# Ranks, placing and weighing of a routed group: from the start of a step to the middle of it

## The chip, the core and the metric

The kernel runs on one core of a Trainium2 chip. Its engines are PE (TensorE: matmuls, with PEld for the loads of weights), DVE (VectorE), ACT (ScalarE), POOL (GpSimd) and SP (SyncE, which only issues DMAs). Each works through its own queue in order and waits on semaphores. The metric is the time of one execution on the device in microseconds (us); less is better.

## What is computed

A small language-model block: the token embedding, attention with a residual, and a mixture of experts with one expert per token, with a residual. There are 32 sequences of 128 tokens, 256 channels, 16 heads and 8 experts. Cut to what matters:

```python
h = weight[x]
h = h + attention(layernorm(h))
xf = layernorm(h).reshape(N, D)
scores = softmax(xf @ wg)
top1 = argmax(scores)
combine_w = scores[top1]
rank = cumsum(one_hot(top1), axis=0)[top1] - 1
valid = rank < capacity
slot = where(valid, top1 * capacity + rank, trash)
buf[slot] = xf
y = gelu(buf @ W1 + b1) @ W2 + b2
h = h + where(valid, y[slot], 0) * combine_w
```

The rank of a token within its expert counts all tokens before it that went to the same expert, so the groups of tokens have to be ranked one after the other.

## The kernel before

The attention and routing phase works on 16 groups of two sequences (256 tokens). It is a software pipeline of 21 steps, `i` = 0 to 20, and each step has eight units, `s` = 0 to 7. In step `i`, group `i` has its queries, keys and values projected; group `i-1` (and `i-2` for a few units) its scores and their maxima; group `i-2` its shifted scores, their exponentials and masks; group `i-3` the product with the values; group `i-4` the end of attention, the output product and the router's logits; and group `i-5` is ranked and placed. The order on each engine is written out by hand in the function `step` of that engine: `scalar` (ACT), `tensor` (PE), `vector` (DVE), `gpsimd` (POOL), `sync` (SP). Semaphores alone tie the engines together. The expert phase follows; it starts by loading the rows that routing stored.

The names that matter:

- `scores(u)` on ACT (L531) takes the exponential of the shifted scores of a unit, which PE made at L721 in banks C0 and C1. POOL masks them (L473), and PE multiplies them with the values (L829, bank PV).
- `maxima(u)` on DVE (L915) reads the plain scores, L737, from banks S0 and S1. PE's L784 turns the maxima, ACT copies them negated into `nm` (L598).
- `values` on ACT (L541) copies the product with the values to `os`; PE turns it (L706), `divide` on DVE makes `on` from it (L936, L938), PE turns `on` (L627), ACT makes `oth` (L558), DVE `otl` (L922).
- The output product on PE is L685 with `oth` and `otl`: six matmuls into bank M1 for one sequence, then six into M2 for the other. DVE adds both to `h` (L973, after the wait on `pe_O`) and forms the logits `lg` (L979).
- `route` on DVE (L1004 to L1013) ends a step: it forms `dl`, the logits less their maximum, and `oh`, the one-hot choice.
- The ranks' product on PE (L806 to L810) is five matmuls of `oh` with a triangle and with ones, into columns of bank M2.
- `place` on DVE (L1027 to L1042) adds the running counts `base` to the ranks (`cn`), carries `base` on (L1030, semaphore `v_base`), sets tokens over capacity aside (`over`, `pl`, `pm`) and ends with `pos`, the slot number.
- ACT takes the exponentials `ex` of `dl` (L577), `weigh` on DVE sums and inverts them (L1018, L1020).
- `store_slots` on POOL (L409) writes a group's rows to their slots, in units 5 and 7 of step `i`, mostly for group `i-6`.

Banks M0, M1 and M2 are shared: M2 holds the keys' projection (unit 2), the turned maxima (unit 4), the second half of the output product (unit 5), the second sequence's values (unit 7) and the ranks. The waits on `v_base`, `a_nm`, `a_V` and others before these products keep one from writing over what another engine still reads.

Of the kernel before, what the change touches and what calls it, by code (L numbers as in the profile page):

```python
# [170 lines left out]
def attention_phase(nc, sb_in, sem, v):  # L171
# [17 lines left out]
    with ExitStack() as scope:  # L189
# [108 lines left out]
        def value_bank(b):  # L298

            return (bM1, bM2)[b]  # L300
# [203 lines left out]
        def scalar(act):  # L504
# [18 lines left out]
            def step(n, i):  # L523
                def scores(s):

                    g, u = shift_unit(n, i, s, C_LAG)
                    if g:

                        wait(act, pe_C, g.times(UNITS, u + 1))
                        wait(act, pe_PV, g.times(UNITS, u - 3))  # L530
                        act.activation(pt[u % 4][:, :, :], bC[u % 2][:, :].rearrange("p (j t) -> p j t", j=4),  # L531
                                       ACT.Exp, scale=SCALE).then_inc(a_exp, 1)

                def values(g, b):

                    if g:
                        if g.off == 0 and b == 0:
                            for ring in d_fixed:
                                act.wait_ge(ring, 32)
                        wait(act, pe_PV, g.times(UNITS, 4 * b + 4))  # L540
                        act.activation(osb[b][:, :, :], bPV[:, :].rearrange("p (a t) -> p a t", a=QUADS),  # L541
                                       ACT.Copy).then_inc(a_os, 1)

                def first_part(g, done, src, parts, stacked, first_done):

                    wait(act, done, g.times(1, 1))
                    before = g.back(1)
                    wait(act, stacked[before.slot], before.round(16 * TERMS, 16 * TERMS))
                    act.activation(parts[:, 0], src[:, :].rearrange("p (k t) -> p k t", k=KC), ACT.Copy
                                   ).then_inc(first_done, 1)  # L550

                def second_part(g, rest_done, parts, rest, second_done):
                    wait(act, rest_done, g.times(1, 1))
                    act.activation(parts[:, 1], rest[:, :, :], ACT.Copy).then_inc(second_done, 1)

                def from_bank(dst, src, done, g, signal):
                    wait(act, done, g.times(1, 1))
                    act.activation(dst[:, :, :], src[:, :].rearrange("p (k t) -> p k t", k=KC), ACT.Copy  # L558
                                   ).then_inc(signal, 1)

                def heads_of(g, b):

                    act.activation(va[g.slot][:, b, :, 0:DK], value_bank(b)[:, 0:D].rearrange("p (h d) -> p h d", d=DK),
                                   ACT.Copy)
                    act.activation(xg[:, GB * g.off + b, :], value_bank(b)[:, D:D + E], ACT.Copy).then_inc(a_V[b], 1)

                g0, g2, g3, g4, g5, nxt = (group(n, i - k) for k in (0, 2, 3, 4, 5, -1))

                if i == 0:
                    from_bank(xth[0], bM0, pe_T, g0, a_xth)  # L570
                    spread_rows()
                scores(0)
                if g5:
                    wait(act, v_dl, g5.times(1, 1))
                    wait(act, p_rs2, g5.times(1, 1))
                    for b in range(GB):
                        last = act.activation(ex[:, b, :], dl[:, b, :], ACT.Exp,  # L577
                                              scale=h[:, GB * g5.off + b, D + 2:D + 3])
                    last.then_inc(a_ex, 1)

                values(g4, 1)
                scores(1)
                if g0:
                    first_part(g0, pe_Q, bM0, qp, d_q, a_q1)
                scores(2)
                if g0:
                    second_part(g0, v_qr, qp, qr, a_q2)
                if g0:
                    first_part(g0, pe_K, bM2, kp, d_k, a_k1)
                scores(3)  # L590
                if g4:
                    from_bank(oth, bM1, pe_oT, g4, a_oth)
                if g0:
                    second_part(g0, v_kr, kp, kr, a_k2)
                scores(4)
                if g2:
                    wait(act, pe_mT, g2.times(1, 1))
                    act.activation(nm[g2.slot][:, :], bM2[0:GB * H, 0:S], ACT.Copy, scale=-1.0).then_inc(a_nm, 1)  # L598

                    hold(act, a_nm, g2.times(1, 1))  # L600
                    hold(act, pe_C, g2.back(RING - 1).times(UNITS))
                    act.dma_start(qs[g2.slot][KS_ROWS:KS_ROWS + 1, :, :].rearrange("p h (b t) -> p (h b) t", b=GB),
                                  nm[g2.slot][:, :]).then_inc(d_sh[g2.slot], 16)
                scores(5)
                values(g3, 0)
                scores(6)
                scores(7)
                if g0:

                    wait(act, pe_PV, g0.back(RING - 1).times(UNITS))  # L610
                    wait(act, pe_V, g0.times(GB, 1))
                    heads_of(g0, 0)
                if nxt:
                    from_bank(xth[nxt.off % 2], bM0, pe_T, nxt, a_xth)
                if g0:
                    wait(act, pe_V, g0.times(GB, 2))
                    heads_of(g0, 1)
# [3 lines left out]
        def tensor(pe):  # L621
# [87 lines left out]
            def step(n, i):  # L709
                for s in range(UNITS):  # L710
# [40 lines left out]
                    g = group(n, i)  # L751
                    if g and s == 2:
                        wait(pe, a_nm, g.back(3).times(1, 1))
                        wait(pe, v_base, g.back(5).times(1, 2))
                        wait(pe, a_V[1], g.times(1))
                        project(g, bM2, 1).then_inc(pe_K, 1)
                    if g and s == 7:
# [21 lines left out]
                    if g and s == 4:  # L779
                        wait(pe, v_mx, g.times(UNITS, UNITS))  # L780
                        wait(pe, a_k1, g.times(1, 3) if group(n, i) else NG)
                        wait(pe, v_kr, g.times(1, 3) if group(n, i) else NG)
                        wait(pe, v_base, g.back(3).times(1, 2))
                        pe.transpose(bM2[0:GB * H, 0:S], mx[g.slot][:, :, :].rearrange("p h b -> p (h b)"), identf[:, :]).then_inc(pe_mT, 1)  # L784
                    g = group(n, i - 4)
                    if g and s == 5:
                        wait(pe, a_oth, g.times(1, 1))
                        wait(pe, v_otl, g.times(1, 1))
                        wait(pe, a_nm, g.times(1, 3) if group(n, i - 2) else NG)
                        for b in range(GB):  # L790
                            last = passes(value_bank(b)[:, 0:D + E],
                                          [lambda k, t=t, b=b: t[:, k, b * S:(b + 1) * S] for t in (oth, otl)],
                                          [lambda k, w=w: w[3][:, k, :] for w in (wh, wl)])
                        last.then_inc(pe_O, 1)
                    g = group(n, i)
                    if g and s == 1:
                        wait(pe, a_xth, g.times(1, 1))
                        wait(pe, v_xtl, g.times(1, 1))
                        project(g, bM0, 0).then_inc(pe_Q, 1)
                    g = group(n, i - 5)  # L800
                    if g and s == 1:

                        wait(pe, v_oh, g.times(1, 1))
                        wait(pe, a_V[1], g.times(1, 5) if group(n, i - 1) else NG)
                        wait(pe, v_lg, g.times(1, 1))
                        pe.matmul(bM2[:, 0:E], trib[:, :], oh[:, 0, :], start=True, stop=True)  # L806
                        pe.matmul(bM2[:, E:2 * E], trib[:, :], oh[:, 1, :], start=True, stop=False)
                        pe.matmul(bM2[:, E:2 * E], onesb[:, :], oh[:, 0, :], start=False, stop=True)
                        pe.matmul(bM2[:, 2 * E:3 * E], onesb[:, :], oh[:, 0, :], start=True, stop=False)
                        pe.matmul(bM2[:, 2 * E:3 * E], onesb[:, :], oh[:, 1, :], start=False, stop=True  # L810
                                  ).then_inc(pe_rk, 1)
                    g = group(n, i - 3)
                    if g and s == 6:
                        wait(pe, a_q1, g.times(1, 4) if group(n, i) else NG)
# [21 lines left out]
        def vector(dve):  # L836
# [73 lines left out]
            def step(n, i):  # L910
# [34 lines left out]
                if i < 2:  # L945
                    stats1(nxt)
                maxima(0)
                if g5:
                    weigh(g5)
                maxima(1)  # L950
                if g5:
                    place(g5)
                if g0:
                    rest_of(g0, bM0, qp, qr, a_q1, p_q3, v_qr)
                maxima(2)
# [10 lines left out]
                if nxt and i > 1:  # L966
                    stats1(nxt)
                maxima(5)
                if g4:
                    wait(dve, pe_O, g4.times(1, 1))  # L970
                    for b in range(GB):
# [467 lines left out]
```

## Time and profile before

| | |
|---|---|
| median of three runs | 579.31 us (578.82 to 581.01) |
| profiled execution, its own time | 582.32 us |
| profiled execution, span | 580.5 us |
| busy PE / DVE / ACT / POOL | 541.6 / 451.4 / 328.8 / 260.1 us |
| mean granted clock of TensorE | 0.978 |

The span runs from the first to the last instruction of the profile. Busy times are sums over the span; an engine that is busy for less may still be the one that others wait for in a stretch. The granted clock is 1.00 at 2.4 GHz and half of that at 1.2 GHz; a mean below 1.00 over a stretch is a mixture of the two. The attention and routing phase fills a little over the first 312 us, the experts the rest.

### The profile page before, as it was taken

What the parts mean: (1) busy time and instruction counts of PE and PEld (TensorE: products, weight loads), DVE (VectorE), ACT (ScalarE), POOL (GpSimd) and SP (SyncE); (2) the same over time, 40 slices, a digit from 0 to 9 for tenths busy, and PEclk for the clock granted to TensorE, in tenths of its full rate; (3) what the DMA queues carried; (4) which work ended last, traced back from release to release, by engine and by line L of the source; (5) the groups of instructions that cost most, each with busy time, mean ns of one, the idle gap of its engine ahead of it and who ended that gap; (6) DMA issues with size and microseconds to landing.
All of it is one profiled execution on the core that took longest, in us unless ns stands there. A gap on an engine that the chain in (4) does not pass through costs nothing.

```text
span 580.5 us, 14316 instructions
## 1 busy us (share of the span) xinstructions
PE 541.6 (93%) x5179; PEld 465.2 (80%) x5179; DVE 451.4 (78%) x1212; ACT 328.8 (57%) x728; POOL 260.1 (45%) x346
## 2 busy tenths in 40 slices
PE   7887899999999999998789999999999999999991
PEld 4666677777878887775554799999999999999991
DVE  7355689999989999988646596969788787969660
ACT  3343665666666667665433683839292938475620
POOL 6656777777767677765553003030303021212121
PEclk9998999999999999999879999999999999999997
DMA  3889877665656666651111504333343425130000
GB/s 112 182 214 269 247 204 206 172 196 169 181 151 183 169 174 176 183 167 38 40 55 61 178 9 136 105 108 126 111 128 101 136 75 160 35 133 16 22 21 13
DMA packets 55349, 74.94 MB, mean 129 GB/s; under 512 B 8243, under 2 KB 47402, under 8 KB 54704
## 3 DMA queue, kind: packets, MB, share of 16 engines
q1 hardware_dynamic: 49264, 61.24, 36.6%
q0 software_dynamic: 5248, 12.66, 6.8%
q8 instruction: 42, 0.69, 0.5%
q10 hardware_dynamic: 768, 0.13, 0.1%
q14 instruction: 27, 0.22, 0.1%
HBM read 28.47 MB, written 19.10 MB: 82 GB/s over the span
## 4 chain that ended last, share of the span: by engine, by line
PE 50%; DVE 25%; issue 8%; DMA 5%; ACT 5%; POOL 3%; SPq 1%; POOLq 0%; ACTq 0%; DVEq 0%
PE M L685 13%; PE S L1283 6%; PE C L1283 6%; PE C L721 5%; PE PV L829 5%; PE PV L1304 5%; DVE wel L1315 4%; PE S L737 3%; DVE acc L1376 3%; DMA qs<-nm 3%; PE M L627 3%; DVE xne L1325 2%; DVE mx L915 2%; DVE xl L1338 2%; ACT hh L1216 2%
## 5 line engine op out<-in xcount | busy, mean ns | idle before, releaser
L1175 POOL DMA_INDIRECT out_dram<-ys,xs x40 | 39.6, 991 | 205.5 <-DVE ys L1358 182.8
L531 ACT ACTIVATE pt<-C 128x512 f32<-128x512 f32 x128 | 76.0, 595 | 55.4 <-PE C L721 46.3
L473 POOL TENSOR_SCALAR_AFFINE_SELECT pt<-pt 128x512 f32<-128x512 f32 x128 | 81.2, 642 | 39.8 <-ACT pt L531 38.8
L1391 DVE TENSOR_TENSOR hl<-gl,hh 128x258 fp32r<-128x258 f32 (+1 forms) x128 | 62.7, 492 | 34.7 <-ACT hh L1216 31.6
L915 DVE TENSOR_REDUCE mx<-S 128x4 f32<-128x512 f32 x128 | 86.6, 681 | 3.8 <-PE S L737 3.7
L1223 ACT ACTIVATE gl<-S,biases 128x384 f32<-128x384 f32 (+1 forms) x64 | 33.9, 531 | 53.7 <-PE S L1283 52.8
L1216 ACT ACTIVATE hh<-gl 128x258 fp32r<-128x258 f32 (+1 forms) x128 | 59.3, 470 | 0.0
L829 PE MATMUL PV<-pt,va 128*32 128x128 f32 x1024 | 54.9, 287 | 2.7 <-ACT os L541 1.2
L721 PE MATMUL C<-qs,ks 97*128 97x128 bf16 x512 | 51.8, 225 | 4.0 <-DMA qs<-nm 3.9
L1304 PE MATMUL PV<-weh,hh 128*128 128x256 f32 x192 | 54.8, 285 | 0.0
L1304 PE MATMUL PV<-weh,hl 128*128 128x256 f32 x192 | 53.9, 281 | 0.0
L1304 PE MATMUL PV<-wel,hh 128*128 128x256 f32 x192 | 53.7, 280 | 0.0
L721 PEld LDWEIGHTS C<-qs,ks 97*128 97x128 bf16 x512 | 29.6, 99 | 29.8 <-issue 23.9
L737 PE MATMUL S<-ks,qs 128*128 128x128 bf16 x512 | 49.4, 219 | 1.2 <-DVE mx L915 1.2
L1315 DVE TENSOR_TENSOR wel<-w_raw,weh 128x512 fp32r<-128x512 f32 x64 | 40.8, 682 | 0.7 <-ACT weh L1189 0.7
L1283 PE MATMUL S<-xh,weh 128*128 128x258 f32 (+1 forms) x128 | 40.2, 314 | 0.1
L1283 PE MATMUL C<-xh,weh 128*128 128x258 f32 (+1 forms) x128 | 39.8, 311 | 0.0
L1283 PE MATMUL S<-xl,weh 128*128 128x258 f32 (+1 forms) x128 | 39.8, 311 | 0.0
L1283 PE MATMUL S<-xh,wel 128*128 128x258 f32 (+1 forms) x128 | 39.8, 311 | 0.0
L1283 PE MATMUL C<-xl,weh 128*128 128x258 f32 (+1 forms) x128 | 39.7, 310 | 0.0
L1283 PE MATMUL C<-xh,wel 128*128 128x258 f32 (+1 forms) x128 | 39.7, 310 | 0.0
L685 PE MATMUL M<-xth,wh 128*128 128x256 f32 x128 | 38.5, 301 | 0.5 <-DVE xtl L922 0.3
(184 smaller groups left out, 1665.3 us busy)
## 6 DMA issues: line engine op xcount, KB each, us to landing
w_raw<-in_L_ffn_W_dram SPq DMA_DIRECT2D x32, 512.0 KB, 5.3
qs<-qp SPq DMA_DIRECT2D x96, 128.0 KB, 2.5
ks<-kp SPq DMA_DIRECT2D x96, 128.0 KB
rows_of_slots<-w_raw SPq DMA_DIRECT2D x6, 877.5 KB
xs<-rows_of_slots SPq DMA_DIRECT2D x7, 650.0 KB
out_dram<-h SPq DMA_DIRECT2D x16, 256.0 KB
ks<-os SPq DMA_DIRECT2D x4, 256.0 KB, 4.8
qs<-os SPq DMA_DIRECT2D x4, 256.0 KB, 5.6
```

Of the source, the lines that this page charges most:

```text
L473: pool.affine_select(out=buf[:, :, :], in_=buf[:, :, :], compare_op=ALU.is_ge, fill=0.0, base=0, pattern=[[0, 4], [1, S]], channel_multipl ...
L531: act.activation(pt[u % 4][:, :, :], bC[u % 2][:, :].rearrange("p (j t) -> p j t", j=4), ACT.Exp, scale=SCALE).then_inc(a_exp, 1)
L685: last = pe.matmul(dst, lhs[a](k), rhs[b](k), start=(m == 0), stop=(m == len(pairs) - 1))
L721: last = pe.matmul(bC[u % 2][:, j * S:(j + 1) * S], ks[g.slot][0:KS_ROWS + 1, hh, b * S:(b + 1) * S], qs[g.slot][0:KS_ROWS + 1, hh, b * S: ...
L737: last = pe.matmul(dst[:, j * S:(j + 1) * S], qs[g.slot][:, hh, b * S:(b + 1) * S], ks[g.slot][:, hh, b * S:(b + 1) * S], start=True, stop ...
L829: last = pe.matmul(bPV[32 * j:32 * j + 32, (u % QUADS) * S:(u % QUADS + 1) * S], va[g.slot][:, b, hh, :], pt[u % 4][:, j, :], start=True, ...
L915: dve.tensor_reduce(mx[g.slot][:, 4 * (u % QUADS):4 * (u % QUADS) + 4, u // QUADS], bS[u % 2][:, :].rearrange("p (j t) -> p j t", j=4), AX ...
L1216: act.activation(hh[:, f, at:to], gl[u % 4][:, 0:to - at], ACT.Copy).then_inc(a_hh, 1)
L1283: last = pe.matmul(up_bank[u % 4][:, 0:to - at], w1[a][:, k, f * P:(f + 1) * P], xt[b][:, k, at:to], start=(m == 0), stop=(m == len(terms) ...
L1304: last = pe.matmul(bank[:, 0:D], ht[b][:, c, j * P:(j + 1) * P], w2[a][:, c, :], start=(m == 0), stop=(m == len(terms) - 1))
L1315: dve.tensor_tensor(wl[q][:, c * PC:(c + 1) * PC], raw[q][:, c * PC:(c + 1) * PC], wh[q][:, c * PC:(c + 1) * PC].bitcast(F32), ALU.subtrac ...
L1391: dve.tensor_tensor(hl[:, f, at:to], gl[u % 4][:, 0:to - at], hh[:, f, at:to].bitcast(F32), ALU.subtract).then_inc(v_hl, 1)
```

## The change

In every step the ranks' product of group `i-5` moves on PE from the end of unit 1 to unit 5, between the shifted and plain scores of that unit and the output product of group `i-4`. Only the last group keeps unit 1, since its step has no output product. On DVE, weighing (after the first maxima) and placing (after the second) both move behind the maxima of unit 5, now placing first. On ACT the exponentials `ex` move from behind the first `scores` to behind the fourth, ahead of `nm`. The second half of the output product, which writes over the ranks in M2, gets a wait for `v_base` of that placing; the older waits on `v_base` are set to one group earlier.

```diff
@@ scalar, step
                 scores(0)
-                if g5:
-                    wait(act, v_dl, g5.times(1, 1))
-                    wait(act, p_rs2, g5.times(1, 1))
-                    for b in range(GB):
-                        last = act.activation(ex[:, b, :], dl[:, b, :], ACT.Exp,
-                                              scale=h[:, GB * g5.off + b, D + 2:D + 3])
-                    last.then_inc(a_ex, 1)
...
                     second_part(g0, v_kr, kp, kr, a_k2)
+                if g5:
...
+                    last.then_inc(a_ex, 1)
                 scores(4)
@@ tensor, step
-                        wait(pe, v_base, g.back(5).times(1, 2))
+                        wait(pe, v_base, g.back(6).times(1, 2))
...
-                        wait(pe, v_base, g.back(3).times(1, 2))
+                        wait(pe, v_base, g.back(4).times(1, 2))
...
+                    g = group(n, i - 5)
+                    if g and s == (5 if group(n, i - 4) else 1):
+
+                        wait(pe, v_oh, g.times(1, 1))
+                        wait(pe, v_lg, g.times(1, 1))
+                        wait(pe, a_V[1], g.times(1, 5) if group(n, i - 1) else NG)
+                        wait(pe, a_nm, g.times(1, 4) if group(n, i - 2) else NG)
+                        pe.matmul(bM2[:, 0:E], trib[:, :], oh[:, 0, :], start=True, stop=True)
...
                         for b in range(GB):
+                            if b == 1:
+                                wait(pe, v_base, g.times(1, 1))
                             last = passes(value_bank(b)[:, 0:D + E],
...
-                    if g and s == 1:
@@ vector, step
                 maxima(0)
-                if g5:
-                    weigh(g5)
                 maxima(1)
-                if g5:
-                    place(g5)
...
                 maxima(5)
+                if g5:
+                    place(g5)
+                    weigh(g5)
```

The order on PE in step 12 before, at the start of unit 5's output product (line, operation, what is written from what, shape, and the semaphores waited for):

```order
L737 MATMUL S1<-ks3,qs3 128x128 [waits v_mx]
L737 MATMUL S1<-ks3,qs3 128x128 x3
L685 MATMUL M1<-wh3,oth 128x264 [waits a_nm,v_otl,a_oth]
L685 MATMUL M1<-wl3,oth 128x264
L685 MATMUL M1<-wh3,otl 128x264
...
L685 MATMUL M2<-wh3,oth 128x264
L685 MATMUL M2<-wl3,oth 128x264
```

Both halves follow the scores at once, and nothing stands between M1 and M2. The same place on PE now (lines of the changed kernel):

```order
L736 MATMUL S1<-ks3,qs3 128x128 x3
L791 MATMUL M2<-oh,trib 128x8 [waits a_V1,a_nm,v_lg,v_oh]
L792 MATMUL M2<-oh,trib 128x8
L793 MATMUL M2<-oh,onesb 128x8
L794 MATMUL M2<-oh,onesb 128x8
L795 MATMUL M2<-oh,onesb 128x8
L684 MATMUL M1<-wh3,oth 128x264 [waits a_nm,v_otl,a_oth]
L684 MATMUL M1<-wl3,oth 128x264
L684 MATMUL M1<-wh3,otl 128x264
...
L684 MATMUL M2<-wh3,oth 128x264 [waits v_base]
L684 MATMUL M2<-wl3,oth 128x264
```

The ranks stand ahead of the first half, and the second half waits for `base`. On DVE the maxima of unit 5 were followed at once by the additions to `h`, before:

```order
L915 TENSOR_REDUCE mx3<-S1 128x4 [waits pe_S]
L973 TENSOR_TENSOR h<-M1,h 128x256 [waits pe_O]
L973 TENSOR_TENSOR h<-M2,h 128x256
L979 SCALAR_TENSOR_TENSOR lg<-xg,std1,M1 128x8 [waits p_sd1,a_V1]
L979 SCALAR_TENSOR_TENSOR lg<-xg,std1,M2 128x8
```

The additions waited only for the output product. Now placing and weighing, which stood between the first, second and third maxima of the step, come first on DVE:

```order
L917 TENSOR_REDUCE mx3<-S1 128x4 [waits pe_S]
L1028 TENSOR_TENSOR cn<-M2,base 128x16 [waits v_base,pe_rk]
L1031 TENSOR_TENSOR base<-M2,base 128x8 [waits v_cn]
L1032 TENSOR_TENSOR over<-cn,limit 128x16
L1035 SCALAR_TENSOR_TENSOR pl<-over,cn 128x16 [waits v_over]
L1038 TENSOR_TENSOR pm<-pl,oh 128x16 [waits v_pl]
L1043 TENSOR_REDUCE pos3<-pm 128x2 [waits d_slot3,v_pm]
L1019 TENSOR_REDUCE se<-ex 128x2 [waits a_ex]
L1021 RECIPROCAL h<-se 128x2 [waits v_se]
L974 TENSOR_TENSOR h<-M1,h 128x256 [waits pe_O]
L974 TENSOR_TENSOR h<-M2,h 128x256
```

Eight instructions now stand between the maxima and the additions.

## Rows read from the trace of the kernel before

**Rows 1.** Stretches of the span: length, busy us (count) by engine, clock, DMA.
```profile
core 0: us, PE busy (x) PEld busy (x) DVE busy (x) ACT busy (x) POOL busy (x), PEclk, DMA share, GB/s
86.03:168.31 82.28, 78.52 (x993) 62.98 (x991) 78.22 (x231) 51.95 (x115) 62.40 (x84) 1.00 0.65 185
168.31:246.22 77.91, 77.83 (x992) 62.85 (x990) 73.63 (x229) 52.55 (x115) 54.90 (x76) 1.00 0.62 172
246.22:312.33 66.11, 57.70 (x651) 39.99 (x650) 45.41 (x166) 29.76 (x63) 36.50 (x49) 0.90 0.23 73
```
**Rows 2.** PE in order of time, step 12: start, length (us), what, [idle before].
```profile
199.47 0.18 PE L806 MATMUL M<-oh,trib 128*128 128x8 bf16 x1
...
199.68 0.43 PE L829 MATMUL PV<-pt,va 128*32 128x128 f32 x8
...
205.79 0.36 PE L685 MATMUL M<-wh,oth 128*128 128x264 f32 x1
...
206.59 0.28 PE L685 MATMUL M<-wh,oth 128*128 128x264 f32 x1
...
207.21 0.28 PE L685 MATMUL M<-wh,otl 128*128 128x264 f32 x1
...
210.56 0.41 PE L627 MATMUL M<-identf,xn 128*128 128x128 f32 x2
```
**Rows 3.** DVE in order of time, step 12.
```profile
199.25 0.15 DVE L1018 TENSOR_REDUCE se<-ex 128x2 f32<-128x16 f32 x1
...
199.52 0.67 DVE L915 TENSOR_REDUCE mx<-S 128x4 f32<-128x512 f32 x1
200.11 0.16 DVE L1027 TENSOR_TENSOR cn<-M,base 128x16 f32<-128x16 f32 x1
200.30 0.17 DVE L1030 TENSOR_TENSOR base<-M,base 128x8 f32<-128x8 f32 x1
...
201.09 0.68 DVE L929 TENSOR_TENSOR qr<-M,qp 128x512 f32<-128x512 f32 x1
...
204.53 0.69 DVE L922 TENSOR_TENSOR otl<-M,oth 128x512 fp32r<-128x512 f32 x1
...
206.88 0.68 DVE L915 TENSOR_REDUCE mx<-S 128x4 f32<-128x512 f32 x1
207.52 0.76 DVE L973 TENSOR_TENSOR h<-M,h 128x256 f32<-128x256 f32 x2
...
209.99 0.42 DVE L938 TENSOR_TENSOR on<-M,rec 128x256 f32<-128x256 f32 x1
```
**Rows 4.** ACT in order of time, step 12.
```profile
197.57 0.49 ACT L577 ACTIVATE ex<-dl,h 128x8 f32<-128x8 f32 x2
...
203.91 0.60 ACT L558 ACTIVATE oth<-M 128x512 fp32r<-128x512 f32 x1
...
205.40 0.25 ACT L598 ACTIVATE nm<-M 32x128 bf16<-32x128 f32 x1
```
**Rows 5.** POOL in order of time, step 12.
```profile
207.99 0.64 POOL L473 TENSOR_SCALAR_AFFINE_SELECT pt<-pt 128x512 f32<-128x512 f32 x1
208.80 1.04 POOL L409 DMA_INDIRECT rows_of_slots<-h,pos  x1 [0.17 <-issue]
```
**Rows 6.** All engines in order of time, step 6: placing, and PE behind it.
```profile
103.02 0.17 DVE L1027 TENSOR_TENSOR cn<-M,base 128x16 f32<-128x16 f32 x1 [0.25 <-PE M L810]
...
105.57 0.69 DVE L929 TENSOR_TENSOR qr<-M,qp 128x512 f32<-128x512 f32 x1
...
107.05 0.42 DVE L938 TENSOR_TENSOR on<-M,rec 128x256 f32<-128x256 f32 x1
...
107.53 0.33 PE L627 MATMUL M<-identf,on 128*128 128x128 f32 x1 [0.88 <-DVE on L938]
```
**Rows 7.** PE's waits from 247 to 312 us: us, times, longest.
```profile
PE M L806 <- DVE oh L1013: 3.3, 4, 1.0
PE M L627 <- DVE on L938: 2.7, 4, 1.5
...
PE M L706 <- ACT os L541: 0.7, 1, 0.7
```

More of the change, by code:

```diff
@@ L594, in step @@
                     second_part(g0, v_kr, kp, kr, a_k2)
+                if g5:
+                    wait(act, v_dl, g5.times(1, 1))
+                    wait(act, p_rs2, g5.times(1, 1))
+                    for b in range(GB):
+                        last = act.activation(ex[:, b, :], dl[:, b, :], ACT.Exp,
+                                              scale=h[:, GB * g5.off + b, D + 2:D + 3])
+                    last.then_inc(a_ex, 1)
                 scores(4)
@@ L782, in step @@
                         wait(pe, v_kr, g.times(1, 3) if group(n, i) else NG)
-                        wait(pe, v_base, g.back(3).times(1, 2))
+                        wait(pe, v_base, g.back(4).times(1, 2))
                         pe.transpose(bM2[0:GB * H, 0:S], mx[g.slot][:, :, :].rearrange("p h b -> p (h b)"), identf[:, :]).then_inc(pe_mT, 1)
+                    g = group(n, i - 5)
[5 more added lines that the diff above has]
+                        pe.matmul(bM2[:, 0:E], trib[:, :], oh[:, 0, :], start=True, stop=True)
+                        pe.matmul(bM2[:, E:2 * E], trib[:, :], oh[:, 1, :], start=True, stop=False)
+                        pe.matmul(bM2[:, E:2 * E], onesb[:, :], oh[:, 0, :], start=False, stop=True)
+                        pe.matmul(bM2[:, 2 * E:3 * E], onesb[:, :], oh[:, 0, :], start=True, stop=False)
+                        pe.matmul(bM2[:, 2 * E:3 * E], onesb[:, :], oh[:, 1, :], start=False, stop=True
+                                  ).then_inc(pe_rk, 1)
                     g = group(n, i - 4)
@@ L799, in step @@
                         project(g, bM0, 0).then_inc(pe_Q, 1)
-                    g = group(n, i - 5)
-                    if g and s == 1:
[L803 to L811, printed above, removed]
                     g = group(n, i - 3)
```

## The prediction

> **What bounds the kernel now.** Three views were read in this order: the busy time by stretches, the order of time on each engine inside one step, and the waits of TensorE. The attention part runs in steps; the ranks' product L806 to L810 runs once in each and serves here as a mark. Between its starts, steps 10 to 14 take 77.91 us, 15.58 each, and TensorE is busy 77.83 of it [rows 1]: PE is the bound there, and anything it waits for lengthens the step. Steps 5 to 9 take 82.28 us with PE busy 78.52 and DVE 78.22: two engines near their limit. The stretch from the mark of step 15 to the end of routing, 66.11 us, has PE busy 57.70 and a granted clock of 0.90, so part of it ran at 1.2 GHz and not at 2.4; here waits count, not work. What follows, the experts, is not touched. A sum is made against the profiled execution (span 580.5 us, its own time 582.32 us) and added to the median of the runs, 579.31 us, 0.5% below it.
>
> **What the change moves.** Five matmuls on PE, two exponentials on ACT, eight small instructions on DVE per group; none is new. No DMA moves by itself: the stores of slot numbers keep their place on POOL's queue and read numbers of an earlier step, except for group 14, whose store in step 19 now waits for the later placing; the end of routing is then still set by group 15. So the price is that of waits. Step 12 is worked through; steps 5 to 14 all have its order.
>
> **PE, unit 1.** Without the five matmuls PE goes from the projection to the next product at once: from 199.47 to 199.68, 0.21 us gained per step [rows 2].
>
> **PE, unit 5: the new wait.** The second half of the output product writes bank M2, which holds the ranks until DVE has added them to `base`. When is `base` ready? DVE's stretch is dense from `otl` on: it starts at 204.53, and `oth`, which it reads, ends at 203.91 + 0.60 = 204.51 [rows 3, 4]. So DVE can't begin it sooner, though weighing and placing no longer stand ahead of it; the time they leave becomes a wait there. The maximum of unit 5 starts at 206.88; `cn` starts 0.59 after such a maximum (199.52 to 200.11), so at 207.47; `base` follows 0.19 later (200.11 to 200.30) and lasts 0.17: ready at 207.83. A hand-over from DVE to PE took 0.06 (`on` ended at 107.05 + 0.42 = 107.47, PE started at 107.53) [rows 6], so the second half begins at 207.89 in place of 206.59. A half that begins after a wait takes 0.80 to the start of the next (205.79 to 206.59) where six plain spacings of 0.124 (0.62 over five, 206.59 to 207.21) take 0.74, so its last matmul starts at 207.89 + 0.68 = 208.57, not 207.21: 1.36 late. Less the 0.21 of unit 1, **each step grows by 1.15 us**. The ranks themselves cost nothing more here: ACT now issues two exponentials, 0.49 us, ahead of `nm`, on which ranks and output product both wait, so they start at up to 205.79 + 0.49 and take 0.21; with 0.80 for the first half PE is ready at 207.29, still before 207.89. They are hidden under the wait for `base`; without that cover they would cost up to 0.49 a step, the 0.21 being given back in unit 1.
>
> **DVE behind it.** Placing takes 0.98 (200.11 to 201.09), weighing 0.27 (199.25 to 199.52) [rows 3]: from 207.47 to 208.72. The additions to `h` wait for the output product, whose last matmul now ends at 208.57 + 0.28 = 208.85; they start 1.36 later than before. `on`, which ended at 209.99 + 0.42 = 210.41, and PE's transposes of `xn` at 210.56, which wait for it, shift alike. So far nothing more is late. But placing may itself be stretched: in step 6 it took 105.57 - 103.02 = 2.55 us, not 0.98 [rows 6]. The new place has POOL beside it: `pl`, its fourth of six, would start about half of 0.98 after `cn` (an estimate, 207.96), and a selection runs from 207.99 to 208.63 [rows 5]. Ends: no stretch, 15.58 + 1.15 = 16.73 per step; the whole 1.57 of step 6, where DVE ends at 210.29, `on` at 213.18, and PE's transposes start at 213.24 in place of 210.56: + 2.68 - 0.21, so 18.05. I take that `pl` is held to the selection's end, 0.58, since that row lies right at its place: DVE ends at 209.30, 1.78 late, `on` at 212.19, PE at 212.25, + 1.69 - 0.21 = 1.48: **17.06 per step**.
>
> The Trainium skill, page "SBUF — State Buffer", section "Who interferes with whom", says that a DVE instruction with two SBUF inputs contends only with a GpSimd instruction that reads SBUF, and that the one that starts first keeps the shared port for its whole length. By that rule the store that POOL issues at 208.80 would not stretch placing and the worst case of step 6 could come only from selections; the sum by it is the 17.06 above, with 18.05 cut off. The rows of step 6 don't decide between the two.
>
> **Steps 5 to 14.** 10 x 17.06 = 170.6 against 82.28 + 77.91 = 160.19: + 10.4; ends 167.3 (+ 7.1) and 180.5 (+ 20.3). Steps 5 to 9 lose less, since the wait of 0.88 for `on` behind the stretched placing, which stands in step 6 [rows 6] and alike in 5 and 7, goes with it.
>
> **Steps 15 to 20.** Here DVE has time in unit 5, and PE waits 3.3 us for `oh` at the ranks in four steps, 2.7 for `on` in four, 0.7 for `os` [rows 7]. The wait for `oh` goes in three of the four (the last group's ranks stay in unit 1): 2.5 by the mean. `os` no longer stands behind the exponentials on ACT: 0.7. `on` comes up to 1.25 sooner on DVE, but is late next itself, behind the maxima, the transposes and, in step 18, POOL's selections: I take half, 1.35. Against it stand the exponentials ahead of `nm` in step 15 and the ranks ahead of the output product, 0.49 + 0.21. Together **- 3.8**; ends - 5.9 (all waits, no cost) and - 1.8 (only those for `oh`, with the cost).
>
> **Sum:** + 10.4 - 3.8 = + 6.6: a span of 587.1 us, 588.9 by the profiled execution's own time, 585.9 us by the median.
>
> **The rivals.**
> 1. *Placing is held for long* (as in step 6, in every step): 18.05 a step, + 20.3 - 1.8 to - 3.8: about 596 us. For it: three of its instructions read two operands of SBUF, and selection and store follow each other closely there [rows 5]. Against it: the store starts only when `pm` should be through.
> 2. *`base` is early; faster.* The place is the second half in unit 5: if `base` were ready at 207.23 or sooner, 0.60 earlier than I find, PE would not wait for it, and a step would cost 15.58 to 16.07. Ten of them are - 4.4 to + 0.5; with - 3.8 that is 571 to 576, I say 574 us. For it: DVE is rid of 1.25 us ahead of `otl`. Against it: `oth` ended 0.02 before `otl` started, so `otl` follows PE, not DVE.
> 3. *About the same:* no stretch (+ 7.1), and the last steps give back all waits and some of the half clock (- 5.9 and more): 579.3 to 580.5 us. For it: 0.90 of clock leaves up to some us to gain. Against it: shorter waits on PE uncover those on ACT and POOL.
> 4. *The clock falls in the steady steps.* The new idle time on PE comes in one piece per step. In steps 5 to 7 a wait of 0.88 per step left the granted clock at 1.00 [rows 1, 6]; if it fell to half, the twelve matmuls of the output product alone would take 12 x 0.12 = 1.4 us more each time: + 14, about 600 us.
> 5. *The change doesn't do what it says:* nothing moves, 579.3 us. The order of instructions speaks against it.
>
> **How the numbers follow.** Forecast 0.52, rival 1 0.13, rival 2 0.10, rival 3 0.18, rival 4 0.05, rival 5 0.02. A measurement of this kernel can tell about 0.5%, 2.9 us, from no change. Slower by more: the forecast, 1 and 4, 0.70. Same: 3 and 5, 0.20. Faster: 0.10. The range leaves out rival 2 below and rival 4 and the upper end of 1 above: 579.3 to 595.0 us.
>
> **What would show it.** In the changed profile the first matmul of the output product into M2 should show a wait for DVE's `base` of 0.5 to 1 us in steps 5 to 14, and the marks should lie 16.7 to 17.1 us apart there; `over`, `pl`, `pm` should last 0.17 but for one of about 0.75; PE's waits of 0.88 for `on` in unit 3 of steps 5 to 7 and those for `oh` in steps 17 to 19 should be gone. Marks 15.6 to 16.1 apart with no wait for `base` mean rival 2; waits for `on` before the transposes of `xn` of over 1 us, rival 1; a granted clock under 1.00 between the marks, rival 4.

## The result, and the profile after

| | before | after |
|---|---|---|
| median of the runs | 579.31 us | 588.94 us (585.69 to 590.21) |
| ratio to before, 95% | | 1.0145 [1.0123, 1.0166] |
| profiled execution, own time / span | 582.32 / 580.5 us | 585.69 / 584.0 us |
| mean granted clock of that execution | 0.978 | 0.992 |

The changed kernel is 9.6 us slower; the forecast was 6.6 us. The two profiled executions differ by only 3.4 us: that of after is the fastest of its five runs and has the highest clock among them (the others 0.983 to 0.987), that of before lies 3.0 above its median. The medians are the result, the profiles tell where it comes from; a length of the last steps, whose clock changes from one execution to the next, is read with its clock beside it.

The ranks no longer stand at one place in the step, so the transposes of the maxima (`mx`, one in each step from 2 to 17) serve as marks here, in both kernels. The windows from the mark of step 5 to that of step 10, from there to that of step 15, and from there to the last `pos`, columns as in [rows 1]. Before:

```profile
92.27:173.45 81.18, 78.31 (x993) 62.94 (x991) 76.62 (x231) 52.17 (x116) 60.60 (x81) 1.00 0.64 182
173.45:251.37 77.92, 77.84 (x994) 62.86 (x991) 74.26 (x231) 52.55 (x116) 54.93 (x75) 1.00 0.62 172
251.37:312.16 60.79, 52.38 (x578) 35.66 (x576) 40.52 (x151) 26.03 (x57) 33.81 (x45) 0.89 0.22 71
```

After:

```profile
90.33:176.84 86.51, 79.54 (x995) 63.08 (x991) 75.54 (x231) 53.05 (x116) 60.85 (x81) 1.00 0.62 173
176.84:263.72 86.88, 79.39 (x993) 63.00 (x991) 77.84 (x231) 53.03 (x116) 55.23 (x75) 1.00 0.55 154
263.72:315.64 51.92, 46.53 (x582) 31.57 (x580) 41.10 (x157) 25.87 (x59) 33.44 (x45) 1.00 0.26 83
```

Steps 5 to 14 take 173.39 us in place of 159.10, **+14.3**. PE was busy for 77.84 of 77.92 and is now busy for 79.39 of 86.88: it waits for about 1.5 us in each step. The last steps take 51.92 in place of 60.79, **-8.9**, and PE's busy time there falls by 5.85 for the same matmuls: the clock, 0.89 before and 1.00 after. The remaining 3.0 are waits. With -1.9 ahead of that (1.2 of it between the marks of steps 4 and 5, where the first ranks have left unit 1) this gives the 3.5 by which the spans differ; the experts take the same time, 268.3 and 268.4 us.

What PE waits for in the ten full steps, after (us, times, longest):

```profile
PE M L684 <- DVE base L1031: 6.1, 10, 0.6
PE M L626 <- DVE on L940: 4.5, 9, 0.5
PE M L791 <- ACT nm L597: 3.7, 10, 0.4
```

Before, a wait for `on` of 0.88 stood in three of them [rows 6], and steps 10 to 14 had none. All three of the new ones are those that the prediction reckoned with: `base` at the output product, `on` at the transposes of `xn`, and `nm` at the ranks. Step 12 of after, all engines in order of time, which answers to [rows 2 to 5]:

```profile
207.33 0.69 DVE L931 TENSOR_TENSOR qr<-M,qp 128x512 f32<-128x512 f32 x1 [0.36 <-ACT qp L549]
...
210.14 0.69 DVE L931 TENSOR_TENSOR kr<-M,kp 128x512 f32<-128x512 f32 x1 [0.90 <-ACT kp L549]
...
211.49 0.69 DVE L924 TENSOR_TENSOR otl<-M,oth 128x512 fp32r<-128x512 f32 x1
...
213.13 0.17 PE L791 MATMUL M<-oh,trib 128*128 128x8 bf16 x1 [0.37 <-ACT nm L597]
...
214.44 0.16 DVE L1028 TENSOR_TENSOR cn<-M,base 128x16 f32<-128x16 f32 x1
214.63 0.17 DVE L1031 TENSOR_TENSOR base<-M,base 128x8 f32<-128x8 f32 x1
...
214.85 0.39 PE L684 MATMUL M<-wh,oth 128*128 128x264 f32 x1 [0.62 <-DVE base L1031]
214.91 0.17 DVE L1035 SCALAR_TENSOR_TENSOR pl<-over,cn 128x16 f32<-128x16 f32 x1
214.96 0.64 POOL L473 TENSOR_SCALAR_AFFINE_SELECT pt<-pt 128x512 f32<-128x512 f32 x1
...
215.12 0.50 DVE L1038 TENSOR_TENSOR pm<-pl,oh 128x16 f32<-128x16 f32 x1
...
216.02 0.73 DVE L974 TENSOR_TENSOR h<-M,h 128x256 f32<-128x256 f32 x2
...
216.94 1.10 DVE L881 TENSOR_SCALAR xn<-h,mv,rs 128x256 f32<-128x256 f32 x2
...
217.26 0.63 POOL L473 TENSOR_SCALAR_AFFINE_SELECT pt<-pt 128x512 f32<-128x512 f32 x1 [0.46 <-ACT pt L531]
...
218.83 0.42 DVE L940 TENSOR_TENSOR on<-M,rec 128x256 f32<-128x256 f32 x1
...
219.41 0.41 PE L626 MATMUL M<-identf,xn 128*128 128x128 f32 x2 [0.51 <-DVE on L940]
```

Read it from `otl` on. DVE runs without a gap from there to `on`. The second half of the output product starts 3.36 us after `otl` (214.85 - 211.49), just where it was put ahead of time (207.89 - 204.53). `pm` lasts until POOL's selection is over, at 215.60; `h` follows weighing at once and so starts when DVE is free, not when PE is done; `xn` takes 1.10, and with `on` late the transposes wait again. Now the first two lines: DVE waits 0.36 for `qp` ahead of `qr`, where it had no wait before, and 0.90 for `kp` ahead of `kr`, where before it was 0.18:

```profile
203.18 0.69 DVE L929 TENSOR_TENSOR kr<-M,kp 128x512 f32<-128x512 f32 x1 [0.18 <-ACT kp L549]
```

So 1.08 of the 1.25 us that weighing and placing used to take there went into waits of DVE. At the old place this work stood ahead of such a wait; now it stands in the chain that PE waits for.

PE's waits in the last steps of after, from the mark of step 15 on; before they are [rows 7]:

```profile
PE PV L831 <- POOL pt L473: 1.4, 2, 1.0
PE S L736 <- DVE mx L917: 1.3, 2, 0.9
PE M L791 <- DVE oh L1014: 0.8, 1, 0.8
PE M L791 <- ACT nm L597: 0.7, 2, 0.4
PE PV L831 <- ACT os L541: 0.5, 1, 0.5
...
PE M L626 <- DVE on L940: 0.2, 1, 0.2
```

Three of the four waits for `oh` are gone (3.3 to 0.8), those for `on` almost all (2.7 to 0.2), and others have come up from behind: POOL's masks, the maxima, `nm`.

### The profile page after: what moved, and what is told of

The parts are those of the page before. It is cut to its first block, busy times and chain, and to the rows that moved or that the text cites. A ratio compares the mean times of both kernels' runs of the same rounds, so it can differ in the third digit from the quotient of the medians.

```text
span 584.0 us, 14331 instructions
## 1 busy us (share of the span) xinstructions
PE 536.6 (92%) x5179; PEld 459.4 (79%) x5179; DVE 452.0 (77%) x1212; ACT 329.8 (56%) x728; POOL 260.7 (45%) x346
## 4 chain that ended last, share of the span: by engine, by line
PE 45%; DVE 32%; issue 8%; ACT 6%; DMA 4%; POOL 2%; SPq 2%; POOLq 0%; ACTq 0%; DVEq 0%
PE M L684 11%; PE S L1284 6%; PE C L1284 6%; PE PV L1305 5%; DVE mx L917 4%; DVE wel L1316 4%; PE PV L831 4%; PE C L720 4%; DVE acc L1377 3%; PE M L626 3%; PE S L736 2%; DVE xne L1326 2%; DVE xl L1339 2%; DVE xn L881 2%; ACT hh L1217 2%
```

## The experiments

The theory: in the full steps DVE has slack in one place only, ahead of `kr`, and whatever is moved behind `otl` lies on a loop from DVE to PE and back; in the last steps PE waits for `oh` and `on`, so the change helps there. Rivals: one single wait (`base`, or `on`) carries the loss and the rest is hidden, so that mending it makes the change pay; or the gain in the last steps is only a matter of the profiled execution.

**Only the last steps.** The new order from step 16 on, the old one up to there. The condition stands at each moved piece, the older waits on `v_base` go with it.

```diff
-                    if g and s == (5 if group(n, i - 4) else 1):
+                    if g and s == 5 and group(n, i - 4) and (i >= NG):
...
+                    if g and s == 1 and not (group(n, i - 4) and (i >= NG)):
```

> The new order in steps 16 to 20 alone, the old one in steps 5 to 15. Theory: the gain sits in the last steps and the loss in the full ones. Steps 5 to 14 stay at about 159 us together, between the transposes of the maxima of steps 5 and 15, as before; the last steps give back 3.8 us or more, up to the 8 that the changed kernel's profile shows where no half clock fell into them: 571 to 576 us, faster than both kernels. Rival: the gain of the last steps in that profile was the clock alone; then 578 to 580 us, no change.

Measured 573.03 us, 0.9892 [0.9851, 0.9933] of before: 6.4 us faster, by medians. Its windows, the same three stretches as above:

```profile
91.88:172.69 80.81, 78.30 (x994) 62.95 (x991) 76.72 (x231) 52.15 (x116) 60.55 (x81) 1.00 0.65 184
172.69:250.59 77.90, 77.85 (x993) 62.83 (x991) 74.25 (x231) 52.57 (x116) 54.92 (x75) 1.00 0.63 172
250.59:303.06 52.47, 47.41 (x576) 32.28 (x575) 40.09 (x149) 25.49 (x57) 33.38 (x45) 0.97 0.25 80
```

The full steps are those of before, the last steps nearly those of after. PE's waits in the last stretch read like after's, too. So the last steps gain, in the medians and not only in one execution, and this version beats both kernels.

**Only the full steps.** The new order up to step 15 and the old one from 16 on; the same diff with `i < NG`.

> The new order in steps 5 to 15 alone, the old one in 16 to 20. Theory: steps 5 to 14 take about 173.5 us as in the changed kernel, 13 to 14 more than before, and nothing comes back later: 592 to 594 us. Rival: the last steps gained nothing by themselves, then this kernel is as fast as the changed one, 587 to 590 us.

Measured 593.32 us, 1.0229 [1.0186, 1.0272]: +13.9 by medians against 579.44 for before. Its last two windows:

```profile
178.87:265.70 86.83, 79.37 (x993) 62.98 (x991) 77.81 (x231) 53.05 (x116) 55.09 (x75) 1.00 0.56 154
265.70:324.83 59.13, 50.54 (x581) 34.02 (x581) 41.87 (x159) 26.44 (x59) 33.79 (x45) 0.91 0.23 73
```

The loss sits in the full steps, 17.37 each as in after, and the gain is missing. The two halves together make +7.5 where the whole change makes +9.6; the intervals of the two are some 2.4 us to each side, so this agrees.

**The wait for `base` away.** The ranks go to bank M0, which nothing else uses there, and the wait moves to M0's next writer.

```diff
-                        pe.matmul(bM2[:, 0:E], trib[:, :], oh[:, 0, :], start=True, stop=True)
+                        pe.matmul(bM0[:, 0:E], trib[:, :], oh[:, 0, :], start=True, stop=True)
...
-                            if b == 1:
-                                wait(pe, v_base, g.times(1, 1))
...
+                        wait(pe, v_base, g.times(1))
                         turn_values(bM0, g, 0)
```

> As the changed kernel, but the ranks are written to bank M0, which is free in unit 5, so the second half of the output product has no wait for base any more. Theory: two waits bind one after the other; without that for base (0.62 us a step) the additions to h still stand behind placing and weighing, and PE's transposes of xn wait longer for on: a step goes from 17.37 to about 17.0 us only, 585 us in all. Rival: the wait for base carries the loss; then a step falls to about 16.0 us, 575 us in all.

Measured 591.02 us, 1.0185 [1.0144, 1.0227]: no gain against after (588.94; the two intervals overlap). In the profiled execution, the slowest of its four (595.9 us), most steps take 17.0 to 17.7 and two of them 19.1. One of these (step 12), in order of time:

```profile
216.83 0.36 PE L684 MATMUL M<-wh,oth 128*128 128x264 f32 x1 [0.26 <-ACT nm L597]
...
218.83 0.50 DVE L1038 TENSOR_TENSOR pm<-pl,oh 128x16 f32<-128x16 f32 x1
...
220.64 1.42 DVE L881 TENSOR_SCALAR xn<-h,mv,rs 128x256 f32<-128x256 f32 x2
...
223.42 0.63 PE L626 MATMUL M<-identf,xn 128*128 128x128 f32 x4 [1.65 <-DVE on L940]
```

Nothing waits for `base`, the output product runs through, and PE comes to the transposes of `xn` that much sooner and waits 1.65 there instead. DVE's chain from `otl` to `on` sets the step whether or not PE stops for `base` on the way: in after the one wait lay under the other. `xn` in that chain shows it best: in steps 5 to 7 it took 0.73 to 0.75 here, and the steps took 17.02 to 17.06; where it took some 1.42 and the clock did not fall, they took 17.69 to 17.72. And the windows around that place, in this step from the transposes on, and in the next from the same wait on:

```profile
223.42:227.50 4.08, 4.08 (x36) 2.88 (x37) 3.57 (x14) 1.68 (x5) 2.16 (x3) 0.58 0.15 53
...
241.00:245.50 4.50, 2.96 (x41) 2.35 (x42) 4.29 (x17) 2.34 (x7) 1.71 (x3) 1.00 0.60 182
```

After a wait of 1.65 in one piece the granted clock was 0.58 for 4 us, so mostly 1.2 GHz, and the step took 19.11 in place of the 17.69 next to it; after the same wait in the next step it stayed at 1.00. Of the six steps with such a wait it fell in two. The last steps of this execution, whose order is that of after but for the bank of the ranks:

```profile
269.80:325.37 55.57, 50.05 (x580) 34.46 (x580) 41.21 (x158) 26.20 (x59) 33.42 (x45) 0.91 0.24 78
```

PE is idle here for 5.5 us, as in after (5.4), and yet the granted clock was 0.91 and not 1.00.

**The wait for `on` away.** Only `cn` and `base` stay ahead of the output product's additions; the rest of placing and weighing goes behind `on`.

```diff
                 maxima(5)
                 if g5:
-                    place(g5)
-                    weigh(g5)
+                    count(g5)
...
                     divide(g3, 0, bM0)
+                if g5:
+                    place(g5)
+                    weigh(g5)
```

> As the changed kernel, but only the two additions that free the ranks' bank (cn, base) stay ahead of the additions to h on DVE; the rest of placing, and weighing, stand behind the division of unit 6. Theory: the wait for on ahead of the transposes of xn (0.50 us a step) goes, the wait for base stays: a step of about 16.85 us, 583 to 585 us in all. Rival: what stands ahead of h on DVE carries the loss; then about 16 us a step, 575 us.

Measured 602.18 us, 1.0378 [1.0333, 1.0422], the slowest of all: a clear miss. What PE waits for in its full steps:

```profile
PE M L684 <- DVE base L1033: 6.1, 10, 0.6
PE M L791 <- ACT nm L597: 3.3, 9, 0.4
PE M L684 <- DVE xtl L924: 2.9, 10, 0.3
PE S L736 <- DVE mx L917: 2.2, 7, 0.3
```

The wait for `on` is gone as meant, but the pieces behind `on` push back `xtl`, which the projection of the queries needs, and the maxima, which free the banks of the plain scores. There is no gap on DVE there to take them. From step 8 on most steps take 18.1. The list holds PE's idle time alone and doesn't cover all of this: PE's busy time from step 10 to 14 grew too, to 82.14 from 79.39 in after, for the same matmuls at a clock of 1.00.

**Weighing alone put back.** Exponentials and weighing as before; ranks and placing as in after.

```diff
                 maxima(0)
+                if g5:
+                    weigh(g5)
                 maxima(1)
...
                 if g5:
                     place(g5)
-                    weigh(g5)
```

> As the changed kernel, but the exponentials on ACT and weighing on DVE are back at their old places in unit 0; ranks and placing stay in unit 5. Theory: the ranks and the exponentials ahead of nm are hidden under the wait for base, so only DVE's 0.27 us ahead of h is saved: a step of about 17.1 us, 585 to 587 us in all (the last steps may lose some of it, since os stands behind the exponentials again). Rival: the 0.37 us that ranks wait for nm have a price of their own; then a step of 16.7 us, 582 us.

Measured 587.07 us, 1.0121 [1.007, 1.0173], which can't be told from after; the full steps take 16.90. In step 12, the lines to set against those of after:

```profile
213.75 0.39 PE L684 MATMUL M<-wh,oth 128*128 128x264 f32 x1 [1.01 <-DVE base L1032]
...
214.02 0.50 DVE L1039 TENSOR_TENSOR pm<-pl,oh 128x16 f32<-128x16 f32 x1
...
215.73 0.73 DVE L881 TENSOR_SCALAR xn<-h,mv,rs 128x256 f32<-128x256 f32 x2
216.16 0.80 POOL L473 TENSOR_SCALAR_AFFINE_SELECT pt<-pt 128x512 f32<-128x512 f32 x1 [0.45 <-ACT pt L531]
```

One wait is left, 1.01 for `base`. It is the sum of the two that stood there in after, 0.37 for `nm` and 0.62 for `base`: without the exponentials ahead of `nm` PE comes sooner and waits longer, so these were hidden under `base`. And 0.27 us of weighing saved 0.47 a step, because `xn` now starts before the selection and takes 0.73 again, not 1.10. The 4.4 us that the full steps won are lost again in the last ones: 57.65 in this profiled execution, where PE waits 3.6 for `os`, which stands behind the exponentials again.

**Both waits away, by the third and the fourth together.**

> Ranks in bank M0 and placing split, both together. Theory: with both waits gone PE is the bound again, but nm comes 0.37 us later behind the exponentials and is no longer hidden: a step of about 15.9 us, 575 us in all. Rival: another wait takes the place of the two, 16.5 us and more a step.

Measured 592.25 us, 1.0204 [1.0149, 1.0258], a miss; steps of 16.5 to 17.3. Its waits in the full steps:

```profile
PE M L684 <- ACT nm L597: 2.9, 11, 0.3
PE M L684 <- DVE xtl L924: 2.6, 9, 0.3
PE S L736 <- DVE mx L917: 2.5, 7, 0.8
```

**And the exponentials behind `nm`.** The same kernel, with the block of `ex` on ACT moved behind the copy of `nm`.

> As the kernel with ranks in bank M0 and placing split, and the exponentials stand behind nm and its transfer on ACT. Theory: the last of the three costs goes, a step of 15.6 to 15.7 us, and the last steps keep their gain: 570 to 575 us, faster than before. Rival: the exponentials delay the masks there and PE waits for those: no better than with the exponentials ahead of nm.

Measured 588.73 us, 1.0156 [1.0115, 1.0198], a miss again; most steps 16.3 to 16.4. Its waits in the full steps:

```profile
PE PV L831 <- ACT os L541: 3.1, 9, 0.6
PE M L684 <- DVE xtl L924: 2.6, 9, 0.3
PE S L736 <- DVE mx L917: 1.4, 3, 0.9
```

Neither `base`, `on` nor `nm` holds PE any more, and a step is still 0.8 longer than before: with the exponentials moved on ACT it is `os` that comes late, and on DVE still `xtl`. The time of the whole hides what was won. In the profiled executions of the last two runs the ten full steps take 168.6 and 165.3 us, 4.8 and 8.1 less than in after; the last steps take 58.30 and 59.27 in place of 51.92, the second of them so:

```profile
256.73:316.00 59.27, 49.71 (x580) 34.12 (x580) 40.85 (x158) 25.92 (x57) 32.06 (x44) 0.91 0.23 72
```

PE waits there for the maxima (2.6), POOL's masks (2.3) and `oh` (1.8). So the rival of a single guilty wait fell: taking `base` or `on` away alone, by these edits, won nothing, and with `base`, `on` and `nm` all gone 6.2 of the 14.3 us that the full steps had lost remain. Why splitting placing costs the last steps their gain was not tested apart. Behind `otl` two places on DVE were tried, ahead of `h` and behind `on`, and both made PE wait; the old place, ahead of DVE's wait for `kp`, cost PE no wait in steps 10 to 14.

## Why the prediction came out as it did

Direction and range held: 588.9 lies 3.0 above the forecast and inside 579.3 to 595.0. That it came so close is partly luck, since its two parts missed to opposite sides: by the medians of the half changes the full steps cost 13.9 and not 10.4, and the last ones gave 6.4 and not 3.8. Step by step:

- *Base.* The second half of the output product starts 3.36 us after `otl`, as worked out. The run with weighing put back leaves this wait alone and gives 16.90 a step where the prediction's lower end was 16.73.
- *Unit 1.* Here the first term was mis-sized: "0.21 us gained per step". From the transposes to the next `otl` a step took 9.55 before (15.58 less 6.03), and takes 9.45 after (17.37 less 7.92), so 0.10 was gained. From the last matmul of the projection to the next product PE took 0.33 before (199.35 to 199.68) and takes 0.22 after (206.38 to 206.60): part of the gap belonged to the end of the projection and stayed there.
- *The ranks hidden under base.* Shown by 0.37 + 0.62 against 1.01.
- *Placing held by the selection.* The mechanism was right, the instruction and the size were not: "`pl` is held to the selection's end, 0.58". `pl` started 0.05 ahead of the selection and took its 0.17; `pm` behind it was held, 0.50 in place of 0.17, so 0.33 in each of the ten steps.
- *The rest of DVE's chain "shift alike".* This step failed: `xn` did not shift alike, it grew from 0.73 to 1.10 in nine of the ten steps, and the transposes started 0.16 after `on` ended, not 0.06 (the rows before already had 0.15 there, 210.41 to 210.56). In step 7 of after a second store of rows took the place of that selection: `xn` took 0.73, and the step 17.02. Sum per step: 17.06 - 0.25 for the smaller hold, + 0.37 for `xn`, + 0.10 for the hand-over, + 0.10 for unit 1 = 17.38, measured 17.37 in step 12. Over ten steps the forecast was 170.6 and 173.39 were measured, 2.8 more; a further 1.1 of the growth is that the ranks as marks gave 160.19 for the steps before and the maxima give 159.10.
- *The last steps.* "- 3.8" was too little: by itself this part is worth 6.4 us in the medians. The waits in the profiles gave 3.0, near the term: among them 2.5 for `oh` as put down, 2.5 for `on` and not 1.35, and against them 2.8 for masks, maxima and `nm` where 0.7 was put. What the prediction left to a rival is the half clock, which took less of PE's time in these profiles (5.85 us of its busy time in after, 4.97 in the run of the last steps alone). That fewer waits are the reason is not shown: with the ranks in M0, PE waited hardly more there than in after, at a clock of 0.91. How much of the 6.4 us is clock and how much waits in a median run can't be told, since the clock of these steps changes between executions.
- *The rivals.* Placing was not held for long, and `base` was not early. *About the same* had the last steps nearly right (- 5.9 and more), but placing was held and the full steps cost more than its + 7.1. In the changed kernel the clock did not fall in the full steps; in the run without the wait for `base` it did, in two steps, for 1.4 us each. That is the size the rival gave, by chance: it reckoned with the twelve matmuls of the output product, and the clock fell behind the wait for `on`.

A row of the kernel before pointed to the stretch of `xn`. With DVE 1.78 late, as the prediction had it, `xn` was headed for 208.46 + 1.78 = 210.24, and the row of POOL that follows those of [rows 5] has two selections just there:

```profile
209.86 1.23 POOL L473 TENSOR_SCALAR_AFFINE_SELECT pt<-pt 128x512 f32<-128x512 f32 x2
```

The Trainium skill, page "SBUF — State Buffer", section "Who interferes with whom", says that the instruction which starts first keeps the port that DVE shares with GpSimd. The rows agree on who waits: `pl` ahead of the selection was not stretched, `pm` behind its start was. They don't bear out that the other is held for the whole length, as the prediction took it from that section: `pm` ended 0.02 after the selection and `xn` 0.15, though alone the one takes 0.17 and the second half of the other 0.41 (POOL's recorded spans are rough). The same section names `tensor_scalar` among the DVE operations that can take that port, though it has only one tensor as input, and the prediction had applied the rule to instructions with two inputs alone. `xn` is a `tensor_scalar`: its second half began as the selection started (0.32 after 216.94) and it took 1.10; with weighing put back the selection started at 0.43, that half was already under way, and it took 0.73; there the selection took 0.80 in place of 0.64.

## What to carry to other kernels

Before work is moved, find what the engine waits for at the old place: if it stands ahead of a wait of its own engine that is long enough it costs nothing there, and behind the last such wait it reaches whoever waits for that engine next. When several waits follow one chain, taking one away moves it to the next, so look for the loop that closes on itself in one step and count the engine's time along it. A pipeline's full steps and its last steps can want opposite orders; giving each its own was worth 6.4 us here where the change for both cost 9.6. And a whole time can hide a gain in one part behind a loss in another, so read it by its parts.

## What was not expected of the hardware

- `xn`, a DVE operation with one tensor of SBUF as input, was stretched by POOL's selection from 0.73 to 1.10, and to 1.42 where two selections followed each other (the run with the ranks in M0). In step 12 of after it ended 0.15 us after the selection, though its second half alone takes about 0.40; so the rows don't show DVE standing still for the whole selection.
- The store of rows that POOL issues did not stretch `xn`: before, it ran beside its second half in most steps and `xn` took 0.73; in the last run, where the store began 0.12 into `xn`, 0.76 to 0.78.
- Equal waits of PE of 1.65 us were followed by a granted clock of 0.58 over 4 us in one step and of 1.00 in the next (the run with the ranks in M0).
